# Scan loop of a Mamba layer: three input products made on GpSimd, the sums over states one state later

## The chip, the cores and the metric

One Trainium2 chip, all 8 cores. Every core runs the same program on the batch rolled by its own number and writes the result for one image of the eight, 64 channels of 32x32. The time is that of the slowest core, in microseconds of the device. Three runs of the kernel before are shown, with a median of 195.22 us.

## The reference

Four layers, each `x = x + layer(groupnorm(x))`: a 3x3 windowed attention, a small gate with covariance statistics, a Mamba block, and a pair of expert convolutions. The change touches the Mamba block. There the 64 channels are cut into 4 chunks of 16; per chunk 32 inner channels (so 128 rows for one image) and 16 states n are scanned over the 1024 pixels t:

```
xi  = silu(conv(x_in)) ;  x_dbl = xi @ x_proj      # dt, B (16 states), C (16 states)
dt  = softplus(dt_rank @ dt_proj + dt_b) ;  A = -exp(A_log)
h_n[t] = exp(dt[t] * A_n) * h_n[t-1] + dt[t] * B_n[t] * xi[t]
y[t]   = sum_n h_n[t] * C_n[t] + D * xi[t]
y      = (y * silu(z)) @ out_proj
```

After it come a rotary mix of y, a skip, a layer norm over the channels and a projection.

## The kernel before, in words

All tiles of the block are 128 partitions (4 chunks x 32 inner channels) by T = 1024 pixels in f32. The scan loop runs over the 16 states, and five engines share each state. The order on every engine is written out by hand; engines wait for one another on counting semaphores, and each takes its instructions strictly in the order of the program.

- **TensorE** (`l2_pe`) spreads row n of B and of C over the 32 inner channels by a matmul with a 0/1 matrix. `b_select` writes B into one of two bank pairs (`b_bank`, banks 6 and 7 for even states, 0 and 1 for odd ones), `c_select` writes C into banks 2 and 3. B of states 0 to 2 and C of state 0 come straight from the activations; all others come from `stack`, which holds the rows in three bf16 parts (high, middle, low). SyncE brings the parts there by twelve small transfers (`l2_sync`, L1820), four when each part is ready: C's first eight states, B's first eight, then the others.
- **ScalarE** (`l2_act`) makes the decay `da = exp(dt * A_n)` (`decay`, L1627, a ring of 4) and copies C from PSUM to SBUF (`c_copy`, L1634, a ring of 3, which waits for the read-out three states back).
- **VectorE** (`l2_dve`) multiplies `dtu = dt * xi` by B in place in PSUM (`products`, L1694) and scans (`scan`, L1702).
- **GpSimd** (`l2_pool`) multiplies the scanned state by C (`read_out`, L1712, into `hc`, a ring of 3), in two halves for states 13 and 14. The last state's read-out is VectorE's (`read_last`, L1721).
- **TensorE** again sums hc over the states in banks 4 and 5 (`y_sum`). For states 0 to 12 it adds each 128x128 block transposed (`transposed`, L1509, eight matmuls). Then ScalarE copies the sums to SBUF (`yTs`, tile dtx, L1678), `y_back` transposes them back, and states 13 to 15 are added straight, with hc as the moving operand (L1526, four passes). `IN_T` = 13 is the first straight state.

In iteration n of the loop TensorE issues `b_select(n + 2)`, which waits until scan n is done, `c_select(n + 1)`, which waits for the copy of C of state n, and then `y_sum(n)`, which waits for read-out n. In iteration 13 `y_back` stands ahead of the sum. `pre_pe` (L1470, L1471) puts two products that the norm needs between the last sums. `read_out` also waits for the sum that frees its place in the ring, and `scan` for the read-out that frees its own.

After the loop the sums pass VectorE (L1764), the output projection (L1601, L1603), the rotary mix, the norm and layer 4. L390 are matmuls with no use but to occupy TensorE at the start of the kernel; L695 and L1800 are one-off or attention-stage operations of GpSimd on the same size of tile.

## Time and profile before

| what | value |
|---|---|
| three runs | 198.17, 195.15, 195.22 us; median 195.22 |
| the profiled execution | 195.11 us, span 193.0 on its slowest core (core 6) |
| spans of the eight cores | 191.2 to 193.0 us |
| granted clock, mean of each core | 1.000 on six cores, 0.997 on core 3, 0.996 on core 6 |
| busy, of the span | TensorE 164.2 (85%), VectorE 149.5 (77%), ScalarE 100.3 (52%), GpSimd 88.1 (46%) |
| scan loop | first scan starts at 113.89, last at 166.44 |
| VectorE in the loop | 16 scans, 36.6 us; 16 products, 19.3 us |

A row of a stretch gives its length, the busy us (instructions) of PE, PEld, DVE, ACT and POOL, the granted clock, the DMA share and GB/s. The span runs from the first to the last instruction of that core; the execution's own time adds 2.1 us around it. All times in the rows are microseconds from the start of the span, unless marked ns. In a timeline a row that stands for several instructions gives their number behind an x, and the brackets at its end give the idle time of the engine just before and who ended it. PE is TensorE's matmuls, PEld its loads of weights, DVE VectorE, ACT ScalarE, POOL GpSimd, SP SyncE. The end of a matmul is modelled and can lie a little behind the start of the next.

### The profile page before, as it was taken

What the parts mean: (1) busy time and instruction counts of PE and PEld (TensorE: products, weight loads), DVE (VectorE), ACT (ScalarE), POOL (GpSimd) and SP (SyncE); (2) the same over time, 40 slices, a digit from 0 to 9 for tenths busy, and PEclk for the clock granted to TensorE, in tenths of its full rate; (3) what the DMA queues carried; (4) which work ended last, traced back from release to release, by engine and by line L of the source; (5) the groups of instructions that cost most, each with busy time, mean ns of one, the idle gap of its engine ahead of it and who ended that gap; (6) DMA issues with size and microseconds to landing.
All of it is one profiled execution on the core that took longest, in us unless ns stands there. A gap on an engine that the chain in (4) does not pass through costs nothing. (4 is left out here: it accounts for less than half of the span.)

```text
span 193.0 us, 2821 instructions; the slowest of 8 cores (191.2 to 193.0 us)
## 1 busy us (share of the span) xinstructions
PE 164.2 (85%) x1059; PEld 77.8 (40%) x1059; DVE 149.5 (77%) x230; ACT 100.3 (52%) x164; POOL 88.1 (46%) x59
## 2 busy tenths in 40 slices
PE   0799998999999998989999979866475576999993
PEld 0254543212222225775456332643242334447481
DVE  0668599899999999868532899999999999953701
ACT  2002778799646163252155898785755746703210
POOL 2000029999999159202005504767757667500000
PEclk9999999999999999999999999999999999999998
DMA  5993002700455000000120024000000000000002
GB/s 152 259 288 120 3 0 54 155 15 8 100 112 109 0 0 3 0 3 0 35 79 0 0 59 106 0 3 0 0 0 0 0 0 2 3 0 0 0 0 54
DMA packets 3037, 8.31 MB, mean 43 GB/s; under 512 B 528, under 2 KB 1040, under 8 KB 2704
## 3 DMA queue, kind: packets, MB, share of 16 engines
q1 hardware_dynamic: 2864, 8.01, 16.3%
q8 instruction: 8, 0.13, 0.3%
q10 hardware_dynamic: 160, 0.13, 0.3%
q14 instruction: 5, 0.04, 0.1%
HBM read 4.47 MB, written 0.26 MB: 25 GB/s over the span
## 5 line engine op out<-in xcount | busy, mean ns | idle before, releaser
L1712 POOL TENSOR_TENSOR hc<-hS,cs 128x1024 f32<-128x1024 f32 (+1 forms) x17 | 35.6, 2098 | 23.0 <-ACT cs L1634 10.5
L695 POOL TENSOR_TENSOR ue<-eT,vT 128x1024 f32<-128x1024 f32 x16 | 31.0, 1972 | 26.0 <-DVE ue L980 26.0
L1702 DVE TENSOR_TENSOR_SCAN hS<-da,PS 128x1024 f32<-128x1024 f32 x16 | 36.6, 2287 | 1.5
L882 PE MATMUL PS<-ue,taps 128*32 128x512 f32 x256 | 30.8, 598 | 0.7 <-ACT vT L734 0.7
L1509 PE MATMUL PS<-cst,hc 128*128 128x128 f32 x104 | 14.2, 279 | 15.5 <-POOL hc L1712 15.5
L1634 ACT ACTIVATE cs<-PS 128x1024 f32<-128x1024 f32 x15 | 15.4, 1024 | 14.4 <-PE PS L1503 14.4
L952 DVE TENSOR_TENSOR on<-PS,rdT 128x1024 f32<-128x1024 f32 x16 | 19.4, 1216 | 1.7 <-PE PS L882 1.1
L962 DVE STREAM_TRANSPOSE oTs<-on 128x1024 f32<-128x1024 f32 x16 | 19.9, 1246 | 0.6
L1509 PEld LDWEIGHTS PS<-cst,hc 128*128 128x128 f32 x104 | 11.2, 140 | 21.4 <-POOL hc L1712 21.4
L1694 DVE TENSOR_TENSOR PS<-dtu,PS 128x1024 f32<-128x1024 f32 x16 | 19.3, 1208 | 0.0
L1627 ACT ACTIVATE da<-dt,An 128x1024 f32<-128x1024 f32 x16 | 18.3, 1142 | 0.0
L901 PE MATMUL PS<-oTs,pa 128*64 128x512 f32 x60 | 16.2, 618 | 0.4 <-DVE oTs L962 0.4
L882 PEld LDWEIGHTS PS<-ue,taps 128*32 128x32 f32 x256 | 6.9, 109 | 22.0 <-issue 20.1
L743 ACT ACTIVATE ue<-ue 64x1024 f32<-64x1024 f32 x12 | 12.7, 1056 | 5.5 <-POOL ue L695 5.2
L390 PE MATMUL PS<-x 128*128 128x512 f32 x8 | 7.7, 1120 | 6.0 <-DMA x<-in_x 6.0
L400 PE MATMUL PS<-sel 128*128 128x512 bf16 x43 | 10.6, 379 | 0.0
L702 POOL TENSOR_TENSOR x<-x,ad 128x512 f32<-128x512 f32 x5 | 6.4, 1278 | 6.3 <-ACT ad L757 6.3
L1503 PE MATMUL PS<-stack,sel 96*128 96x512 bf16 x30 | 8.9, 379 | 0.0
L366 ACT ACTIVATE gv<-gv,cst 128x4 f32<-128x4 f32 x2 | 0.6, 298 | 15.2 <-DVE gv L320 15.2
L541 ACT ACTIVATE xT<-PS 128x512 f32<-128x512 f32 x8 | 4.5, 593 | 7.4 <-PE PS L534 7.4
L415 DVE BATCH_NORM_STATS2 st<-x 128x6 f32<-128x512 f32 x4 | 2.7, 680 | 6.8 <-DMA x<-in_x 6.8
L901 PEld LDWEIGHTS PS<-oTs,pa 128*64 128x64 f32 x60 | 3.0, 134 | 12.4 <-DVE oTs L962 9.0
(310 smaller groups left out, 279.7 us busy)
## 6 DMA issues: line engine op xcount, KB each, us to landing
ue<-ue SPq DMA_DIRECT2D x5, 512.0 KB, 4.1
x<-in_x SPq DMA_DIRECT2D x3, 512.0 KB, 6.8
x<-in_x SPq DMA_DIRECT2D x2, 256.0 KB, 8.5
cst<-in_consts SPq DMA_DIRECT2D x1, 512.0 KB, 10.3
rope<-in_rope SPq DMA_DIRECT2D x1, 512.0 KB, 3.4
pb<-in_pack_b SPq DMA_DIRECT2D x1, 414.0 KB, 9.8
sel<-in_select SPq DMA_DIRECT2D x1, 288.0 KB, 10.3
taps<-in_band SPq DMA_DIRECT2D x1, 256.0 KB, 9.4
```

The source lines that it names most:

```text
L695: G.tensor_tensor(*weighted(s, hh), ALU.mult).then_inc(u_pool, 1)
L743: S.activation(ue[64:128, s % U_RING, heads, :], ue[0:64, (s + 1) % U_RING, heads, :], ACT.Copy).then_inc(u_up, 1)
L882: ins = E.matmul(PS[32 * c:32 * c + 32, bank + r, :], taps[:, hh * HH + c, r, :], ue[:, at:at + 2, hh * HH + c, :], start=True, stop=True, ...
L901: ins = E.matmul(PS[64 * b2:64 * b2 + 64, BK_O + blk % 2, :], A["woT"].rearrange("p (a o) -> p a o", a=2)[:, hh, :], o4[:, :, b2, :, :], s ...
L952: V.tensor_tensor(on[:, i % ON_RING, :, :, :].rearrange("p x b d -> p (x b) d"), PS[:, BK_CV[i % CV_RING]:BK_CV[i % CV_RING] + 2, :].rearr ...
L962: V.transpose(oTs[:, i % ON_RING, :, :, :].rearrange("p (e r) b w -> p r e (b w)", r=2), on[:, i % ON_RING, :, :, :].rearrange("p (r e) b ...
L1509: ins = E.matmul(PS[:, BK_Y + i // 4, (i % 4) * P:(i % 4 + 1) * P], a[:, i * P:(i + 1) * P], K["ident"], is_transpose=True, start=(first a ...
L1627: S.activation(da[:, n % RING, :], dt[:, :], ACT.Exp, scale=An[:, n:n + 1]).then_inc(da_done, 1)
L1634: S.activation(cs[:, n % CS_RING, :], banks(BK_Y if n == 0 else BK_C), ACT.Copy).then_inc(cs_ready, 1)
L1694: V.tensor_tensor(banks(b_bank(n)), dtu[:, :], banks(b_bank(n)), ALU.mult).then_inc(bu_done, 1)
L1702: V.tensor_tensor_scan(hS[:, n % RING, :], da[:, n % RING, :], banks(b_bank(n)), 0.0, ALU.mult, ALU.add).then_inc(scan_done, 1)
L1712: G.tensor_tensor(hc[:, n % HC_RING, a], hS[:, n % RING, a], cs[:, n % CS_RING, a], ALU.mult).then_inc(hc_done, 1)
```

## The change

The products of states 7, 10 and 13 are no longer VectorE's. ScalarE copies the 64 rows that hold B out of PSUM as f32 (`xf`) ahead of its copy of the high part; SyncE writes them to a buffer in device memory (`rows_b`) between the transfers of the high and the middle part, and after the last part reads the rows of one state back, each spread over the 32 partitions of its chunk (`bs`, two places). GpSimd multiplies them by dtu (`pool_product`, into `bu`, two places) ahead of its read-outs 5, 7 and 10. For these states ScalarE writes the decay into the PSUM banks that B would have had, once the scan two states back is done, and the scan reads the decays from PSUM and the inputs from SBUF. `b_select` is left out for them, and `c_select` of the state ahead (6, 9 and 12) is done twice into the same banks.

Each sum is issued one state later: iteration n now ends with `y_sum(n - 1)`, and the last two sums follow each other. `hc` has a ring of 4. `IN_T` is 12: the sums of states 0 to 11 are transposed, the copy and the way back stand behind state 11, and states 12 to 15 are added straight. `hp` (the intermediate of layer 4) shares the buffer of `rot`.

```diff
--- before.py
+++ after.py
@@ -193,6 +193,7 @@
 
 
 def program(nc, inp, out):
+    rows_b = nc.dram_tensor("rows_b", (64, T), F32, kind="Internal").ap()
     ctx = ExitStack()
     with ctx:
         def sb(name, shape, dt=F32):
@@ -1302,8 +1303,9 @@
         def sb2(name, shape, dt=F32):
             return l2.enter_context(nc.sbuf_tensor(name, shape, dt))
         RING = 4
-        HC_RING, CS_RING = 3, 3
-        IN_T = 13
+        HC_RING, CS_RING = 4, 3
+        BY_POOL, AHEAD_OF = (7, 10, 13), (5, 7, 10)
+        IN_T = 12
         BK_C, BK_Y, BK_B = 2, 4, (6, 0)
         BK_LC, BK_PJ, BK_LV, BK_YO, BK_IDLE = (6, 0), (7, 1), (4, 5), 2, 2
         BK_C1, BK_C2 = (2, 3), (4, 5)
@@ -1345,11 +1347,14 @@
         hS = sb2("hS", [P, RING, T])
         hc = sb2("hc", [P, HC_RING, T])
         du = sb2("du", [P, T])
+        xf = sb2("xf", [2 * 32, T])
+        bs = sb2("bs", [P, 2, T])
+        bu = sb2("bu", [P, 2, T])
         yTs = dtx
         mix = sb2("mix", [P, SPAN])
         rot = sb2("rot", [P, SPAN])
         xp = sb2("xp", [P, H // 2, WP])
-        hp = sb2("hp", [P, H // 2, W])
+        hp = rot[:, :].rearrange("p (r w) -> p r w", w=W)
 
         rope_ready = sem("rope_ready")
         xo_ready = sem("xo_ready")
@@ -1382,6 +1387,10 @@
         stacked = [sem(f"stacked{k}") for k in range(STACKS)]
         b_full = sem("b_full")
         cs_ready = sem("cs_ready")
+        xf_ready = sem("xf_ready")
+        xf_out = sem("xf_out")
+        bs_in = [sem(f"bs_in{i}") for i in range(2)]
+        bu_pool = sem("bu_pool")
         bu_done = sem("bu_done")
         hc_last = sem("hc_last")
         da_done = sem("da_done")
@@ -1470,6 +1479,10 @@
             E.matmul(PS[:, BK_LC[s], 0:SPAN // 2], K["centre"], pre[:, COLS[s]], start=True, stop=False)
             E.matmul(PS[:, BK_PJ[s], 0:SPAN // 2], wpjc[:, :], pre[:, COLS[s]], start=True, stop=False)
 
+        def by_dve(n):
+
+            return n + 1 - sum(g <= n for g in BY_POOL)
+
         def b_bank(n):
 
             return BK_B[n % 2]
@@ -1480,7 +1493,7 @@
                 eng.wait_ge(dabs_ready, HALVES)
             elif n > 1:
                 eng.wait_ge(scan_done, n - 1)
-            if n >= B_DIRECT and (n % N8 == 0 or n == B_DIRECT):
+            if n == B_DIRECT or n == N8:
                 eng.wait_ge(stacked[B_STACK + n // N8], 16 * PARTS)
             for h in range(HALVES):
                 w, a = ((wB[:, n, :, :], u[:, span(h)]) if n < B_DIRECT else
@@ -1497,7 +1510,7 @@
             elif n > 1:
                 eng.wait_ge(cs_ready, n)
             first = BK_Y if n == 0 else BK_C
-            for h in range(HALVES):
+            for h in (tuple(range(HALVES)) * 2 if n + 1 in BY_POOL else range(HALVES)):
                 w, a = ((wB[:, B_DIRECT + n, :, :], u[:, span(h)]) if n < C_DIRECT else
                         (sel[0:PK, n % N8, :], stack[0:PK, C_STACK + n // N8, span(h)]))
                 ins = E.matmul(PS[:, first + h, :], w, a, start=True, stop=True)
@@ -1519,7 +1532,9 @@
                 transposed(a, False).then_inc(y_sums, 1)
                 return
             for h in range(HALVES):
-                if n < NS - 1:
+                if n < TAIL_HC:
+                    eng.wait_ge(hc_done, n + 1)
+                elif n < NS - 1:
                     eng.wait_ge(hc_done, TAIL_HC + HALVES * (n - TAIL_HC) + h + 1)
                 else:
                     eng.wait_ge(hc_last, h + 1)
@@ -1581,19 +1596,19 @@
             eng.wait_ge(skip_ready, 1)
             eng.wait_ge(z_ready, 1)
             transposed(du, True)
-            y_sum(eng, 0)
             for n in range(1, NS):
-                if 3 < n + 2 < NS:
+                if 3 < n + 2 < NS and n + 2 not in BY_POOL:
                     b_select(eng, n + 2)
                 if n + 1 < NS:
                     c_select(eng, n + 1)
-                if n == IN_T:
+                if n == IN_T + 1:
                     y_back(eng)
-                if n == NS - 2:
+                if n == NS - 1:
                     eng.wait_ge(pre_ready, 1)
                     eng.wait_ge(scan_done, NS - 1)
                     pre_pe(eng, 0)
-                y_sum(eng, n)
+                y_sum(eng, n - 1)
+            y_sum(eng, NS - 1)
 
             pairs = y2[:, :].rearrange("p (t two) -> p t two", two=2)
             for h in range(HALVES):
@@ -1622,6 +1637,10 @@
 
         def decay(eng, n):
 
+            if n in BY_POOL:
+                eng.wait_ge(scan_done, n - 1)
+                S.activation(banks(b_bank(n)), dt[:, :], ACT.Exp, scale=An[:, n:n + 1]).then_inc(da_done, 1)
+                return
             if n >= RING:
                 eng.wait_ge(scan_done, n - RING + 1)
             S.activation(da[:, n % RING, :], dt[:, :], ACT.Exp, scale=An[:, n:n + 1]).then_inc(da_done, 1)
@@ -1654,6 +1673,7 @@
                 eng.wait_ge(dexp_ready, s + 1)
                 S.activation(side(dtm[:, :], s), side(dtm[:, :], s), ACT.Ln, bias=1.0).then_inc(dl_ready, 1)
             eng.wait_ge(xd_ps, HALVES)
+            S.activation(xf[:, :], PS[0:2 * 32, 2:4, :].rearrange("p k n -> p (k n)"), ACT.Copy).then_inc(xf_ready, 1)
             S.activation(xhi[:, :], banks(2), ACT.Copy).then_inc(hi_ready, 1)
             eng.wait_ge(dt_ready, 2)
             eng.wait_ge(an_ready, 1)
@@ -1671,7 +1691,9 @@
                     eng.wait_ge(z_ps, 1)
                     S.activation(sz[:, :], banks(BK_Y), ACT.Copy).then_inc(z_ready, 1)
                     continue
-                if n + 3 < NS:
+                if n + 2 in BY_POOL:
+                    decay(eng, n + 2)
+                if n + 3 < NS and n + 3 not in BY_POOL:
                     decay(eng, n + 3)
                 if n == IN_T:
                     eng.wait_ge(y_sums, IN_T)
@@ -1690,17 +1712,29 @@
 
         def products(eng, n):
 
-            eng.wait_ge(b_full, n + 1)
+            eng.wait_ge(b_full, by_dve(n))
             V.tensor_tensor(banks(b_bank(n)), dtu[:, :], banks(b_bank(n)), ALU.mult).then_inc(bu_done, 1)
 
         def scan(eng, n):
 
             eng.wait_ge(da_done, n + 1)
-            eng.wait_ge(bu_done, n + 1)
+            if n in BY_POOL:
+                j = BY_POOL.index(n)
+                eng.wait_ge(bu_pool, j + 1)
+                decays, inputs = banks(b_bank(n)), bu[:, j % 2, :]
+            else:
+                eng.wait_ge(bu_done, by_dve(n))
+                decays, inputs = da[:, n % RING, :], banks(b_bank(n))
             if n >= RING:
                 eng.wait_ge(hc_done, n - RING + 1)
-            V.tensor_tensor_scan(hS[:, n % RING, :], da[:, n % RING, :], banks(b_bank(n)), 0.0,
-                                 ALU.mult, ALU.add).then_inc(scan_done, 1)
+            V.tensor_tensor_scan(hS[:, n % RING, :], decays, inputs, 0.0, ALU.mult, ALU.add).then_inc(scan_done, 1)
+
+        def pool_product(eng, j):
+
+            eng.wait_ge(bs_in[j % 2], 16 * (j // 2 + 1))
+            if j >= 2:
+                eng.wait_ge(scan_done, BY_POOL[j - 2] + 1)
+            G.tensor_tensor(bu[:, j % 2, :], dtu[:, :], bs[:, j % 2, :], ALU.mult).then_inc(bu_pool, 1)
 
         def read_out(eng, n):
 
@@ -1754,7 +1788,8 @@
             products(eng, 0)
             scan(eng, 0)
             for n in range(1, NS):
-                products(eng, n)
+                if n not in BY_POOL:
+                    products(eng, n)
                 scan(eng, n)
             read_last(eng)
 
@@ -1798,7 +1833,10 @@
             G.tensor_scalar(pre[:, :], pre[:, :], skip[:, 0:1], None, ALU.mult).then_inc(pre_ready, 1)
             eng.wait_ge(u_ready, HALVES)
             G.tensor_scalar(du[:, :], u[:, :], D["d"], None, ALU.mult).then_inc(skip_ready, 1)
+            eng.wait_ge(dtu_ready, HALVES)
             for n in range(NS - 1):
+                if n in AHEAD_OF:
+                    pool_product(eng, AHEAD_OF.index(n))
                 read_out(eng, n)
 
         def l0_sync(eng):
@@ -1814,11 +1852,24 @@
         def l2_sync(eng):
             eng.wait_ge(ap_ps, 1)
             eng.dma_start(rope[:, :, :], inp["rope"]).then_inc(rope_ready, 16)
+            def spread_b(j):
+
+                n = BY_POOL[j]
+                if j >= 2:
+                    eng.wait_ge(bu_pool, j - 1)
+                row = rows_b.rearrange("(k q n) t -> k q n t", k=2, n=N8)[n // N8, :, n % N8, :]
+                eng.dma_start(bs[:, j % 2, :], row.unsqueeze(1).broadcast_to([Q, DI, T])).then_inc(bs_in[j % 2], 16)
             for p, ready in enumerate((hi_ready, mid_ready, xlo_ready)):
+                if p == 1:
+                    eng.wait_ge(xf_ready, 1)
+                    eng.dma_start(rows_b, xf[:, :]).then_inc(xf_out, 16)
                 eng.wait_ge(ready, 1)
                 for k in (C_STACK, B_STACK, C_STACK + 1, B_STACK + 1):
                     eng.dma_start(stack[32 * p:32 * p + 32, k, :],
                                   xparts[p][32 * k:32 * k + 32, :]).then_inc(stacked[k], 16)
+            eng.wait_ge(xf_out, 16)
+            for j in range(len(BY_POOL)):
+                spread_b(j)
 
         def l3_pe(eng):
             own_pe(eng, 3)
```

## Rows read from the trace of the kernel before

**Rows 1.** Stretch: length, busy us (instructions) by engine, clock, DMA share, GB/s.

```profile
150.00:160.00 10.00, 6.17 (x36) 3.50 (x36) 9.73 (x7) 5.68 (x6) 6.55 (x4) 1.00 0.00 0
```

**Rows 2.** Timeline of VectorE (start, us, engine, line): scans 0, 4, 15.

```profile
113.89 2.29 DVE L1702 TENSOR_TENSOR_SCAN hS<-da,PS 128x1024 f32<-128x1024 f32 x1
...
127.94 2.29 DVE L1702 TENSOR_TENSOR_SCAN hS<-da,PS 128x1024 f32<-128x1024 f32 x1
130.14 1.21 DVE L1694 TENSOR_TENSOR PS<-dtu,PS 128x1024 f32<-128x1024 f32 x1
...
166.44 2.29 DVE L1702 TENSOR_TENSOR_SCAN hS<-da,PS 128x1024 f32<-128x1024 f32 x1
168.82 1.28 DVE L1721 TENSOR_TENSOR hc<-hS,PS 128x512 f32<-128x512 f32 x2
```

**Rows 3.** Groups by line, VectorE: count, busy us, mean ns, idle before.

```profile
L1702 DVE TENSOR_TENSOR_SCAN hS<-da,PS 128x1024 f32<-128x1024 f32 x16 | 36.6, 2287 | 1.5
...
L1694 DVE TENSOR_TENSOR PS<-dtu,PS 128x1024 f32<-128x1024 f32 x16 | 19.3, 1208 | 0.0
```

**Rows 4.** Chain that ended last, in order of time: start, us, what.

```profile
160.76 1.11 PE PS L1509 x8
...
161.90 1.03 ACT dtx L1678
...
162.97 1.10 PE PS L1509 x8
164.07 1.72 PE PS L1526 x4
165.79 0.43 PE PS L1503 x2
166.22 0.43 PE PS L1470 x2
...
167.09 1.96 PE PS L1526 x4
...
169.91 1.72 PE PS L1526 x4
```

**Rows 5.** Timeline of GpSimd: read-out 4.

```profile
130.36 2.35 POOL L1712 TENSOR_TENSOR hc<-hS,cs 128x1024 f32<-128x1024 f32 x1 [1.15 <-PE PS L1509]
```

**Rows 6.** Groups by line, GpSimd: other operations of 1024 elements.

```profile
L695 POOL TENSOR_TENSOR ue<-eT,vT 128x1024 f32<-128x1024 f32 x16 | 31.0, 1972 | 26.0 <-DVE ue L980 26.0
...
L1800 POOL TENSOR_SCALAR du<-u,pb 128x1024 f32<-128x1024 f32 x1 | 2.8, 2847 | 0.8 <-ACT u L1648 0.8
```

**Rows 7.** Timeline of ScalarE: high part, decay 0, C's copy 14.

```profile
110.92 1.01 ACT L1657 ACTIVATE xhi<-PS 128x1024 bf16<-128x1024 f32 x1
111.84 1.15 ACT L1627 ACTIVATE da<-dt,An 128x1024 f32<-128x1024 f32 x1
...
162.86 1.03 ACT L1634 ACTIVATE cs<-PS 128x1024 f32<-128x1024 f32 x1
```

**Rows 8.** Timeline of SyncE: transfers of the middle and low part.

```profile
114.45 2.49 SPq L1820 DMA_DIRECT2D stack<-xmid  x4
116.99 2.49 SPq L1820 DMA_DIRECT2D stack<-xlo  x4
```

**Rows 9.** Timeline of TensorE: selection 1 of C; a sum late on.

```profile
119.21 0.60 PE L1503 MATMUL PS<-stack,sel 96*128 96x512 bf16 x2
...
157.26 1.10 PE L1509 MATMUL PS<-cst,hc 128*128 128x128 f32 x8 [1.44 <-POOL hc L1712]
```

**Rows 10.** DMA issues: count, KB each, median us to landing.

```profile
ue<-ue SPq DMA_DIRECT2D x5, 512.0 KB, 4.1
...
stack<-xlo SPq DMA_DIRECT2D x4, 64.0 KB, 2.0
```

**Rows 11.** Stretch behind the last matmul, columns as in rows 1.

```profile
191.00:192.00 1.00, 0.00 (x0) 0.00 (x0) 0.00 (x0) 0.00 (x0) 0.00 (x0) 0.81 0.43 109
```

**Rows 12.** Group of the page, TensorE: the opening matmuls.

```profile
L390 PE MATMUL PS<-x 128*128 128x512 f32 x8 | 7.7, 1120 | 6.0 <-DMA x<-in_x 6.0
```

## The prediction

> **What bounds the kernel now.** Read first the busy time by stretch. In the middle of the scan loop VectorE is busy 9.73 of 10 us, GpSimd 6.55, ScalarE 5.68, TensorE 6.17 at full clock [rows 1]. So VectorE sets the pace of the loop. Its timeline gives the period: scan 4 starts at 127.94 and scan 15 at 166.44, eleven states in 38.50 us, 3.50 each [rows 2]. A period is one scan (2.29 us) and one product (1.21) [rows 3]; from a scan's start to the next product is 2.20, since neighbours overlap a little, and from product to scan 1.30.
>
> Read next the chain that ended last, because the loop's bound is not the tail's [rows 4]. From 160.76 it is on TensorE with one trip over ScalarE: the transposed sum of state 12, the copy of the sums, their way back (1.10), the straight sum of state 13 (1.72), C's selection (0.43), half the prepared product (2 x 0.43, one of its two rows stands), the sum of state 14 (1.96, of which 0.24 is a wait for GpSimd), the other half (0.87) and the sum of state 15, done at 171.63. TensorE is full from there on, so work that VectorE finishes sooner is worth nothing unless this chain starts sooner.
>
> Read last GpSimd: read-out 4 starts at 130.36, 2.42 after scan 4's start, takes 2.35, and 1.15 of idle time lies ahead of it [rows 5]; the eight after it repeat this every 3.50.
>
> **The change, part by part.** *VectorE's three products.* Taking away the product ahead of scans 7, 10 and 13 makes 2.20 from scan to scan in place of 3.50, which is 3.9 us for three. No row shows two scans in a row. 2.20 is the gap behind a scan where nothing is waited for; the other end is 2.38, from scan 15's start to the read-out behind it, which waited for that scan [rows 2]. I take 2.20, since neither new scan needs the one before. With an opening shift of 0.1 (below) scans start at 128.0 (4), 131.5, 135.0, 137.2 (7), 140.7, 144.2, 146.4 (10), 149.9, 153.4, 155.6 (13), 159.1 and 162.6 (15). Scan 15 is 3.8 us earlier.
>
> *GpSimd's three products.* Same shape and type as a read-out, so 2.35; the ends are 1.97 (the attention stage's products of that size) and 2.85 (a one-input pass of it) [rows 5, 6]. Its queue is now: read-out 4, product 7, read-outs 5 and 6, product 10, read-outs 7, 8, 9, product 13, read-outs 10 and 11. Without a wait these begin at 130.5, 132.8, 135.2, 137.5, 139.9, 142.2, 144.6, 146.9, 149.3, 151.6 and 154.0. None waits: by their scans read-outs 6, 8, 9 and 11 could start at 137.4, 143.1, 146.6 and 152.3. So GpSimd is full from 130.5 on, and read-out 11 ends at 156.3, against 127.94 + 24.50 + 2.42 + 2.35 = 157.2 before: only 0.9 of VectorE's 2.5 us survives at that point. The products are in time for VectorE: 135.2, 142.2 and 151.6 against scans at 137.2, 146.4 and 155.6. A spread row of B must be there by 132.8. Its transfer is issued at about 121, and 512 KB took 4.1 us [rows 10], so it is hidden by over 7 us.
>
> *The decays in PSUM.* One more wait, for the scan two states back, sits in ScalarE's queue. Decay 7 starts when scan 5 is done (133.8) and ends at 135.0, decay 8 at 136.0, the copy of C of state 6 at 137.0; read-out 6 is due at 137.5, scan 7 at 137.2. State 10: scan 8 done at 143.0, decays 10 and 11 until 145.2, the copy of state 9 until 146.2, due 146.9. State 13: scan 11 done at 152.2, decays until 154.5, copy 12 until 155.4, due 156.3. All hidden, with 0.5 to 0.9 to spare. A scan from PSUM decays and SBUF inputs is the old one with its sources changed about; I cost it at nothing.
>
> *The tail.* The trip of the sums moves from behind state 12 to behind state 11. Sum 11 starts when read-out 11 is done, 156.35; the copy of the sums starts 1.14 after it (157.5, by 160.76 to 161.90), the copy of C for state 13 another 0.96 later and takes 1.03 (159.5) [rows 4, 7]. C's selection for 14 is in front of the way back on TensorE and waits for that copy, so the way back starts at 159.95. Then without a gap: way back 1.10, sum 12 now straight 1.72, selection 15 0.43, sum 13 1.72, 0.86, sum 14 1.72 (its wait is gone, read-out 14 ends at 164.6), 0.87, sum 15 1.72: 10.14 us, to 170.1. Before it was 171.63. **Gain 1.5 us.** The last read-out on VectorE ends at 166.3, and sum 15 wants it at 168.4: 2.1 us of the 3.9 are left as idle VectorE time. Read-out 13 (159.5 to 162.0) is late by the trip, but wanted at 163.2. All behind 170.1 is as it was, the shared rot and hp buffer too: rot's last reader is far ahead of hp's writer.
>
> *Sums one state later, the ring of four.* The sum of state n-1 is ready when its turn comes, except 7 and 10, behind a late read-out; nothing behind them is urgent (the selections of B for 11 and 14 have over 1.4 us until their products). Three missing selections of B and three doubled ones of C cancel at 0.43 each, and lie in idle time: before, TensorE waited 1.44 in a period [rows 9].
>
> *The opening.* A new ScalarE copy stands ahead of the high part's; such a copy shifts the next by 0.92 (110.92 to 111.84) [rows 7]. Decay 0 then ends at 113.91, scan 0 started at 113.89: cost 0.1. SyncE issued the stacking transfers back to back, 0.62 apiece [rows 8], and gets one more, so the first low part goes out 0.92 + 0.62 = 1.54 later, and selection 1 of C runs at 120.75 in place of 119.21 [rows 9]. ScalarE copies it until 122.4, and read-outs 1, 2 and 3 run one behind the other until 129.5, one us ahead of read-out 4. B's selection 3, whose rows go out one transfer later, runs until 121.9; its product is due at 123.2 (scan 4's start less 3.50 and 1.30). Hidden, with 1.0 and 1.3 to spare. The row transfer itself is half the size of the 4.1 us one and is over before they are wanted.
>
> **Sum.** The profiled execution took 195.11 (span 193.0 and 2.1 around it); less 1.5 is 193.6. The median shown, 195.22, is 0.1 above, so 193.7. Unknowns: products on GpSimd at 1.97 let it wait for scan 9 and give read-out 11's end at 155.6, a gain of 2.2; at 2.85 they put all 1.5 back, gain 0. Pitches 0.03 below the durations, as VectorE shows, give 0.3 more.
>
> *TensorE's clock.* It was at full speed with TensorE 62% occupied and waits of 1.44 us [rows 1, 9], and my sum keeps it there. Now it waits 2.0 us ahead of sum 7 (142.6 to 144.6) and of sum 10 (151.8 to 154.0), and between 151.8 and 159.5 it works 3.5 us of 7.7 (sums 10 and 11, two selections of B, one of C), under half. With TensorE empty at the end, the clock averaged 0.81 in one microsecond [rows 11], so it does fall here. The Trainium skill (TensorE: Matmul & The Clock Gate, section "HAM oscillation — how this bites in real kernels") tells of a kernel that lost its clock again and again because its matmuls waited between bursts; by that rule the loop before should already have been at risk, which the 1.00 does not show, and the time would be the first rival's 198.1 in place of 193.7.
>
> **Rivals.**
> *The clock falls in the thinned stretch.* It decides if the granted clock drops between 151.8 and 159.5. Matmuls of 128x512 in the opening took 1120 ns each [rows 12], four of the same shape in a straight sum 1.72 us together [rows 4], so the lower level costs a factor of two or more. Sum 11, selection 14, way back and sum 12, 4.4 us of the path, would double: 193.7 + 4.4 = 198.1, slower; if it lasts through all 11.7 us to sum 15, 205. For: two idle stretches of 2.0 us. Against: waits of 1.44 in every period never brought it down, and these are single ones. Chance 0.06.
> *GpSimd is slower on the products*, 2.85 each, or a hand-over of 0.15 at all eleven steps: 195.2, no gain, and slower beyond that. Against: the read-out is the same operation. Chance 0.14.
> *GpSimd keeps up after all*, so that only scans bind: read-out 11 could end at 149.9 + 2.42 + 2.35 = 154.7, 1.6 earlier than in my sum: gain 3.1, 192.1. Even this is short of 2%. The full 3.9 (191.3) needs a tail not bound by TensorE, which [rows 4] speak against. Chance 0.08.
> *The opening is late.* If the row copy holds the low part up to 4.1 us in place of 2.0 [rows 10], the selections come 2.1 later: GpSimd starts its full run 1.1 late, gain 0.4, 194.8. Chance 0.12.
> *The change does nothing*, the scans waiting for GpSimd as VectorE once did for its own products: excluded by 2.1 us or more in the queue above, short of a very late transfer. Counted with the clock's slow end, 0.02.
>
> **How the numbers follow.** My forecast, a gain of 0.9 to 2.2, has 0.58. Its time is 193.7. The range takes the late opening, the lame GpSimd and a little beyond the 2.2: 192.4 to 195.6; left out are the clock, the full keeping up and part of the slow products. A measurement here tells about 2%, 3.9 us, from no change. Over 2% faster is below 191.3: 0.03. Over 2% slower is above 199.1: the long fall of the clock and a transfer that is really late, 0.04. Within: 0.93.
>
> **What would show it.** Scans 7, 10 and 13 starting 2.2 behind their forerunners, none waiting for GpSimd; scan 15 near 162.6. GpSimd without idle time from about 130 to 156, where it was busy 6.6 us in 10. Three products at 2.35. The way back starting near 160 behind ScalarE's copy for state 13, and TensorE full from there to sum 15's end near 170.1. VectorE idle about 3 us between its read-out and the gating product. I am wrong if the loop's saving reaches that end in full, if GpSimd's operations exceed 2.4 us, if the way back starts without waiting for that copy, or if the granted clock leaves 1.00 before 189.

## The result, and the profile after

The changed kernel took 196.80 us in the median of 17 runs (195.42 to 199.63), the kernel before 195.63 beside it. The ratio is 1.0047, with a 95% interval of 1.0028 to 1.0065: half a percent slower, where 193.7 and a gain of 1.5 us had been forecast. The loop did become faster, as planned. What took the gain was the clock of TensorE, the first of the rivals. In some runs, whatever the kernel, the cores of one die or of both show a lower clock and the time is longer; the ratios here leave such runs out.

First the row of the granted clock on the changed kernel's page, in 40 slices of the span, in tenths of full speed. Before, it read 9 up to the last slice:

```profile
PEclk9999999999999999999999999999699856999999
```

The slowest core was core 1. Its stretches (length, then busy us of PE, PEld, DVE, ACT and POOL, granted clock, DMA share, GB/s):

```profile
135.00:140.00 5.00, 2.86 (x10) 1.84 (x11) 5.00 (x3) 3.69 (x4) 4.98 (x3) 0.69 0.20 64
...
150.00:155.00 5.00, 2.92 (x16) 1.64 (x14) 4.91 (x3) 3.62 (x5) 5.00 (x3) 0.90 0.00 0
155.00:160.00 5.00, 4.53 (x15) 2.46 (x14) 4.91 (x4) 1.99 (x3) 3.10 (x2) 0.50 0.00 0
160.00:165.00 5.00, 3.87 (x13) 2.78 (x14) 4.53 (x3) 3.84 (x5) 3.85 (x4) 0.57 0.02 5
```

The same stretches on core 7, where the clock came back before the end:

```profile
145.00:150.00 5.00, 4.02 (x17) 2.61 (x17) 4.91 (x4) 2.64 (x3) 5.00 (x3) 0.66 0.00 0
150.00:155.00 5.00, 3.37 (x22) 2.09 (x20) 4.91 (x3) 4.37 (x5) 5.00 (x3) 1.00 0.00 0
155.00:160.00 5.00, 3.40 (x20) 2.05 (x21) 4.91 (x4) 2.96 (x4) 3.63 (x3) 1.00 0.00 2
```

Each core lost clock, at different moments: the level went from 2.4 to 1.2 GHz (1.00 to 0.50 in the records) once or twice between 135 and 164 (two falls on seven cores, one on core 7). On core 1 the second fall covers 154 to 164, where TensorE is on the path. Core 7 has a single one, from 146 to 149, where nothing waits.

VectorE's timeline shows the loop as predicted (core 1; start, us, engine, line; L1730 are the scans). Scan 7 starts 2.21 behind scan 6 and waits for nothing; scan 15 starts 48.58 behind scan 0 (113.76), where it was 52.55 before [rows 2]:

```profile
134.80 2.29 DVE L1730 TENSOR_TENSOR_SCAN hS<-da,PS 128x1024 f32<-128x1024 f32 x1
137.01 2.26 DVE L1730 TENSOR_TENSOR_SCAN hS<-PS,bu 128x1024 f32<-128x1024 f32 x1
...
162.34 2.29 DVE L1730 TENSOR_TENSOR_SCAN hS<-da,PS 128x1024 f32<-128x1024 f32 x1
```

GpSimd works without a break from 130.2 on; a product (L1737) costs what a read-out does [rows 5], 2.35, and the next starts 2.32 later:

```profile
130.22 2.36 POOL L1746 TENSOR_TENSOR hc<-hS,cs 128x1024 f32<-128x1024 f32 x1 [0.43 <-issue]
132.54 2.35 POOL L1737 TENSOR_TENSOR bu<-dtu,bs 128x1024 f32<-128x1024 f32 x1
134.86 4.71 POOL L1746 TENSOR_TENSOR hc<-hS,cs 128x1024 f32<-128x1024 f32 x2
...
151.13 6.97 POOL L1746 TENSOR_TENSOR hc<-hS,cs 128x1024 f32<-128x1024 f32 x3
```

TensorE's timeline on core 1 (L1501 selects B, L1516 selects C, L1522 are transposed sums and the way back, L1541 straight sums):

```profile
133.17 1.04 PE L1522 MATMUL PS<-cst,hc 128*128 128x128 f32 x8
137.14 1.04 PE L1501 MATMUL PS<-stack,sel 96*128 96x512 bf16 x2 [2.93 <-DVE hS L1730]
137.97 1.06 PE L1516 MATMUL PS<-stack,sel 96*128 96x512 bf16 x2
138.83 1.79 PE L1522 MATMUL PS<-cst,hc 128*128 128x128 f32 x8
...
153.53 1.55 PE L1522 MATMUL PS<-cst,hc 128*128 128x128 f32 x8 [1.83 <-POOL hc L1746]
155.50 1.03 PE L1501 MATMUL PS<-stack,sel 96*128 96x512 bf16 x2 [0.42 <-DVE hS L1730]
156.33 1.06 PE L1516 MATMUL PS<-stack,sel 96*128 96x512 bf16 x2
157.18 1.91 PE L1522 MATMUL PS<-cst,hc 128*128 128x128 f32 x8
158.89 1.06 PE L1501 MATMUL PS<-stack,sel 96*128 96x512 bf16 x2
161.13 1.03 PE L1516 MATMUL PS<-stack,sel 96*128 96x512 bf16 x2 [1.18 <-ACT cs L1653]
161.96 1.91 PE L1522 MATMUL PS<-cst,dtx 128*128 128x128 f32 x8
163.66 2.18 PE L1541 MATMUL PS<-hc,cst 128*128 128x512 f32 x4
...
173.15 1.43 PE L1616 MATMUL PS<-y,wop 128*64 128x512 f32 x3
```

Two things are to be seen. From 134.2 to 137.1 TensorE waits 2.93 us for scan 6: sum 4 is done, state 7 has no selection of B, and there is nothing else in its queue. Behind that the same eight matmuls of a sum that take 1.04 at full clock (133.17) take 1.79 (138.83). And at the end the same again, behind a wait of 1.83 for read-out 10 (153.53), in the stretch of the third state without a selection: selection 14 of B 1.03 in place of 0.60, sum 11 1.91, the way back 1.91 in place of 1.10 [rows 4]. The waits ahead of sum 10 are 1.83 to 1.99 on the seven cores whose clock falls there, and 0.68 on core 7.

To compare cores, take the distance from the start of scan 0 to the start of the output projection (L1616, before L1601). Before, it is 57.72 on all eight cores (on core 6 171.62 less 113.89, within the rounding), and the cores differ only in when scan 0 starts (112.2 to 113.9):

```profile
171.62 1.43 PE L1601 MATMUL PS<-y,wop 128*64 128x512 f32 x3
```

After:

| core | 0 | 1 | 2 | 3 | 4 | 5 | 6 | 7 |
|---|---|---|---|---|---|---|---|---|
| way back behind scan 0 | 46.9 | 48.2 | 46.9 | 46.7 | 47.8 | 47.7 | 46.9 | 46.1 |
| projection behind scan 0 | 57.0 | 59.4 | 57.0 | 56.8 | 57.9 | 57.8 | 57.0 | 56.2 |
| granted clock, 150 to 165 | 0.89 | 0.66 | 0.89 | 0.89 | 0.77 | 0.89 | 0.89 | 1.00 |

Core 7, the one with full clock there, has the forecast gain, 57.72 - 56.20 = 1.52 us. Core 1 has lost 1.67 instead. The time is the slowest core's, so one unlucky core out of eight is enough; the profiled execution took 196.25 us. The other executions agree: in each of the 17 the slowest core is one whose mean clock was 0.956 to 0.974, while no core at 0.988 or 0.989 had a span above 191.8 us.

### The profile page after: what moved, and what is told of

It is laid out like the page before. It is cut to its first block and busy times, and to the rows that moved or that the text cites. A ratio compares the mean times of both kernels' runs of the same rounds, so it can differ in the third digit from the quotient of the medians.

```text
span 194.5 us, 2819 instructions; the slowest of 8 cores (190.7 to 194.5 us)
## 1 busy us (share of the span) xinstructions
PE 166.7 (86%) x1055; PEld 81.5 (42%) x1055; DVE 145.7 (75%) x227; ACT 101.1 (52%) x165; POOL 94.7 (49%) x62
## 5 line engine op out<-in xcount | busy, mean ns | idle before, releaser
L1730 DVE TENSOR_TENSOR_SCAN hS<-da,PS 128x1024 f32<-128x1024 f32 x13 | 29.7, 2286 | 1.2
L1522 PE MATMUL PS<-cst,hc 128*128 128x128 f32 x96 | 14.8, 304 | 2.5 <-POOL hc L1746 2.5
L1716 DVE TENSOR_TENSOR PS<-dtu,PS 128x1024 f32<-128x1024 f32 x13 | 15.7, 1207 | 0.0
L1522 PEld LDWEIGHTS PS<-cst,hc 128*128 128x128 f32 x96 | 12.9, 158 | 6.3 <-POOL hc L1746 4.2
L1646 ACT ACTIVATE da<-dt,An 128x1024 f32<-128x1024 f32 x13 | 14.8, 1140 | 0.0
L1516 PE MATMUL PS<-stack,sel 96*128 96x512 bf16 x36 | 11.6, 422 | 3.0 <-ACT cs L1653 1.9
L1501 PE MATMUL PS<-stack,sel 96*128 96x512 bf16 x20 | 7.3, 455 | 6.4 <-DVE hS L1730 6.4
L391 PE MATMUL PS<-x 128*128 128x512 f32 x8 | 5.6, 867 | 6.8 <-DMA x<-in_x 6.8
```

The source lines that it names most:

```text
L1516: ins = E.matmul(PS[:, first + h, :], w, a, start=True, stop=True)
L1522: ins = E.matmul(PS[:, BK_Y + i // 4, (i % 4) * P:(i % 4 + 1) * P], a[:, i * P:(i + 1) * P], K["ident"], is_transpose=True, start=(first a ...
L1646: S.activation(da[:, n % RING, :], dt[:, :], ACT.Exp, scale=An[:, n:n + 1]).then_inc(da_done, 1)
L1716: V.tensor_tensor(banks(b_bank(n)), dtu[:, :], banks(b_bank(n)), ALU.mult).then_inc(bu_done, 1)
L1730: V.tensor_tensor_scan(hS[:, n % RING, :], decays, inputs, 0.0, ALU.mult, ALU.add).then_inc(scan_done, 1)
```

## The experiments

Theory A: the granted clock falls in the stretches that lack B's selection, and what it costs behind scan 12 on the slowest core is the loss. Theory B: the clock is incidental, the loss is GpSimd's backlog and the row traffic. Where a distance of the projection is given, it is that from scan 0's start to the projection's, as above; with full clock and the changed order it is 56.20.

**C selected once.**

```diff
-            for h in (tuple(range(HALVES)) * 2 if n + 1 in BY_POOL else range(HALVES)):
+            for h in range(HALVES):
```

> The changed kernel with C selected once, not twice, ahead of states 7, 10 and 13; all else as changed. Theory A (the granted clock falls in the stretches that lack B's selection, and its price stands in the slowest core's time): TensorE is emptier still by 0.43 us at each of the three places, the clock falls on all cores at the first and third place and stays low longer, mean clock of a core 0.95 to 0.97, ratio to the kernel before 1.005 to 1.015. Theory B (the clock is incidental; the loss is GpSimd's backlog and the row traffic ahead of the chain): 1.005 as the changed kernel, since the path does not pass those selections.

Ratio 1.0063 (1.0018 to 1.0108); the projection starts 56.8 to 59.9 behind scan 0, two cores near 59.9, none at 56.2; mean clocks 0.964 to 0.982. The ratio alone would fit both theories. That no core is left at 56.2 fits A.

**C selected four times.** The edit is the same line with `* 4`.

> The changed kernel with C selected four times, not twice, at those three places (0.87 us more of TensorE at each, ready before ScalarE wants it). Theory A: fewer cores lose clock or for a shorter time, ratio between 0.993 and 1.003, mean clocks above 0.98. Theory B: 1.005, or a little more for the added work.

Ratio 0.9892 (0.9806 to 0.9977). Seven cores at 56.2, one that lost clock behind 150 at 57.7; mean clocks 0.982 to 1.000. The clock still fell on six cores, but on five of them only ahead of 150. The ratio is below the range that I gave.

**C selected six times.** The same line with `* 6`.

> The changed kernel with C selected six times at those three places (1.73 us more of TensorE than the changed kernel at each; the first idle stretch, 134 to 137, shrinks from 2.9 to 1.2 us, those ahead of sums 7 and 10 to under 0.3). Theory A: the clock stays at 1.00 through the loop on nearly all cores, the way back starts 46.0 us and the last sum ends 56.1 us behind the start of scan 0, as core 7 of the changed kernel showed (46.1 and 56.2), ratio 0.992. Theory B: 1.005 or above, more work on a queue that is late anyway.

Ratio 0.9866 (0.9799 to 0.9933), mean clocks 0.998 to 1.000, and the projection at 56.20 or 56.21 on all eight cores, the way back at 46.13 or 46.14. Nothing but useless matmuls was added, and the kernel went from slower than before to faster than before; theory B has no place for that. TensorE's timeline on core 2 (scan 0 at 112.88):

```profile
131.43 2.76 PE L1516 MATMUL PS<-stack,sel 96*128 96x512 bf16 x12 [0.24 <-ACT cs L1653]
134.03 1.04 PE L1522 MATMUL PS<-cst,hc 128*128 128x128 f32 x8
136.27 0.60 PE L1501 MATMUL PS<-stack,sel 96*128 96x512 bf16 x2 [1.20 <-DVE hS L1730]
...
154.63 0.60 PE L1501 MATMUL PS<-stack,sel 96*128 96x512 bf16 x2 [0.89 <-DVE hS L1730]
...
155.50 1.04 PE L1522 MATMUL PS<-cst,hc 128*128 128x128 f32 x8
156.81 0.61 PE L1501 MATMUL PS<-stack,sel 96*128 96x512 bf16 x2 [0.26 <-DVE hS L1730]
158.58 0.60 PE L1516 MATMUL PS<-stack,sel 96*128 96x512 bf16 x2 [1.16 <-ACT cs L1653]
159.02 1.04 PE L1522 MATMUL PS<-cst,dtx 128*128 128x128 f32 x8
...
169.09 1.43 PE L1616 MATMUL PS<-y,wop 128*64 128x512 f32 x3
```

The twelve matmuls of the repeated selection (131.43) leave 1.20 us of waiting ahead of scan 6's end, where it was 2.93, and the sum behind them takes 1.04. The measured 1.3% is more than the 0.8% of 1.52 us, which the interval just holds; the plain medians, 193.23 against 195.18 us, give 1.0%. What lies beyond I take for the draw of when scan 0 starts on the latest core, which was not separated.

**Only state 12's selection repeated.**

```diff
-            for h in (tuple(range(HALVES)) * 2 if n + 1 in BY_POOL else range(HALVES)):
+            for h in tuple(range(HALVES)) * {6: 2, 9: 2, 12: 6}.get(n, 1):
```

> The changed kernel, C selected six times at state 12 alone, twice at 6 and 9 as changed. Theory A, that only a fall from the third place on is paid for: the clock falls between 134 and 150 as in the changed kernel on all cores, stays at 1.00 from 150 on at nearly all, and the projection starts 56.2 behind scan 0, ratio 0.987 to 0.992. Rival: the low clock of the middle of the loop costs as well, projection over 56.5 and ratio above 0.995.

Ratio 0.9909 (0.9874 to 0.9944). The clock between 130 and 150 is 0.83 to 0.91 on every core, between 150 and 165 it is 1.00 on every core, and the projection starts at 56.19 or 56.20 on all eight. So the first fall is free: TensorE is late there, but nothing waits for it.

**The counterpart.** The same line with `{6: 6, 9: 6, 12: 1}`.

> C selected six times at states 6 and 9 but once at 12, the counterpart of g5_fill_third. Theory A: the clock holds until 150 and falls behind it on nearly all cores, the projection starts 56.7 to 59.5 behind scan 0 and differs from core to core, ratio 1.000 to 1.010, as in the changed kernel though the first two falls are gone. Rival: without the two earlier falls the third stretch holds its clock too, 56.2 on all cores and ratio 0.99.

Ratio 1.0042 (0.9991 to 1.0093), clock 0.66 to 0.89 from 150 to 165 and 1.00 from 130 to 150, projection at 56.8 to 59.8. With one selection in place of two the third stretch is here emptier than in the changed kernel (waits of 2.23 to 2.34 us ahead of sum 10 in place of 1.83 to 1.99), and alone it costs as much as the changed kernel lost (59.8 on the worst core, there 59.4); the ratio by itself is not clear of 1. Core 5, which had lost clock once before, from 125.6 to 129.0, shows the wait for read-out 10 with one selection ahead of it, and the sum behind it at 1.97:

```profile
153.60 0.61 PE L1516 MATMUL PS<-stack,sel 96*128 96x512 bf16 x2 [0.24 <-ACT cs L1653]
156.55 1.97 PE L1522 MATMUL PS<-cst,hc 128*128 128x128 f32 x8 [2.34 <-POOL hc L1746]
```

**Two products only.**

```diff
-        BY_POOL, AHEAD_OF = (7, 10, 13), (5, 7, 10)
+        BY_POOL, AHEAD_OF = (7, 10), (5, 7)
```

with C selected six times ahead of both.

> Only the products of states 7 and 10 go to GpSimd, state 13 stays on VectorE with its selection of B; C is selected six times at states 6 and 9. Theory A: the end is gated from scan 12 on (selection of B for 14, sum 11, the copy of the sums, C's copy for 13, way back), and scan 12 starts as early as with three products, so the way back still starts 46.1 us behind scan 0 and the output projection 56.2 behind it, ratio 0.987 to 0.992 as with three products and six selections, though scan 15 starts 49.9 behind scan 0 in place of 48.6. Rival (GpSimd's backlog gates the end, as the prediction had it): read-out 11 ends over 1 us sooner without product 13, and the way back starts 45.1 or less behind scan 0.

Ratio 0.9895 (0.9865 to 0.9926), and 56.19 or 56.20 on all eight cores with the way back at 46.13, though scan 15 starts 49.90 behind scan 0 in place of 48.58. So product 13 bought nothing. The rival falls too: read-out 11 now ends at 155.29, 40.68 behind scan 0 (114.61 on this core) where it was 42.02 with six selections and three products, and yet sum 11 starts at 42.61 as there. TensorE's timeline names what it stood behind, the selection of B that waits for scan 12 (core 5):

```profile
156.35 0.61 PE L1501 MATMUL PS<-stack,sel 96*128 96x512 bf16 x2 [1.59 <-DVE hS L1730]
156.79 0.59 PE L1516 MATMUL PS<-stack,sel 96*128 96x512 bf16 x2
157.22 1.04 PE L1522 MATMUL PS<-cst,hc 128*128 128x128 f32 x8
```

**The order of the sums alone.** `BY_POOL` and `AHEAD_OF` empty, without the copy `xf`, the row transfers and their waits.

> Only the order of the sums is changed (each sum one state later, ring of four, straight from state 12 on, sum trip behind state 11); all sixteen products stay on VectorE, no rows go through device memory, no copy of them, C selected once. By the chain: selection of B for 14 waits for scan 12 (158.2), so sum 11 runs 159.1 to 160.3, C's copy for 13 ends at 162.3, the way back starts at 162.8 in place of 162.97, and one more straight sum (1.72) follows: last sum done at 172.9 in place of 171.6, ratio 1.006, clock 1.00 in the loop. Theory A says the same and adds that this order alone does not bring the clock down, as every state still has its selection of B. Rival: the new order lets TensorE idle in one piece of 1.5 us a state and the clock falls here too, ratio 1.01 or more.

Ratio 1.0063 (1.0026 to 1.0100), clock 1.00 in the loop, and the projection 58.84 behind scan 0 on all eight cores; I had 172.9 - 113.9 = 59.0. The order alone loses 1.1 us: the way back comes 0.3 earlier and carries a further straight sum. The rival's fall of the clock stayed out, though TensorE waits 1.58 in one piece in each state (152.04 to 153.62, say, on core 6).

**The order of the sums undone, six selections.** Sum n in iteration n, `IN_T` = 13, the way back in iteration 13, the prepared product in iteration 14, as before, with three products on GpSimd:

```diff
-        IN_T = 12
+        IN_T = 13
             transposed(du, True)
+            y_sum(eng, 0)
...
-                y_sum(eng, n - 1)
-            y_sum(eng, NS - 1)
+                y_sum(eng, n)
```

> Three products on GpSimd and C selected six times, but the sums in the order of the kernel before (sum n in iteration n, straight from state 13 on, trip behind state 12). By the queues each selection of B waits behind a sum that waits for a late read-out: the selection for 11 comes at 48.5 us after a start of scan 0 taken as 14.0 where its product is due at 48.4, that for 14 is 0.4 late. Theory A: VectorE loses about 0.5 us, the way back starts 47.5 behind scan 0 and carries one straight sum less (8.4 us to the end), the projection starts 55.9 to 56.4 behind scan 0: ratio about 0.99, so the new order of the sums is worth little. Rival: the order is needed, VectorE waits over 1 us at several states and the ratio is 1.00.

Ratio 1.0341 (1.0304 to 1.0377). My number failed by 6.5 us or more: the projection starts 62.9 to 65.5 behind scan 0. VectorE's timeline on core 5 has products that wait for TensorE's L1501, the selection of B, 3.11 us at state 11 and 2.30 at state 14:

```profile
152.26 1.23 DVE L1716 TENSOR_TENSOR PS<-dtu,PS 128x1024 f32<-128x1024 f32 x1 [3.11 <-PE PS L1501]
...
164.12 1.23 DVE L1716 TENSOR_TENSOR PS<-dtu,PS 128x1024 f32<-128x1024 f32 x1 [2.30 <-PE PS L1501]
```

TensorE's timeline on the same core has that selection (151.63) behind the twelve matmuls of C (146.47), which stand behind a sum that waited 2.67 us for its read-out; the twelve ran partly at the low clock (4.44 us, against 2.75 at 160.01 on this core):

```profile
145.54 1.09 PE L1522 MATMUL PS<-cst,hc 128*128 128x128 f32 x8 [2.67 <-POOL hc L1746]
146.47 4.44 PE L1516 MATMUL PS<-stack,sel 96*128 96x512 bf16 x12
150.75 1.04 PE L1522 MATMUL PS<-cst,hc 128*128 128x128 f32 x8
151.63 0.59 PE L1501 MATMUL PS<-stack,sel 96*128 96x512 bf16 x2
```

This run mixed two edits that do not go together, so it was split:

**The order undone, C selected twice as in the change.**

> The sums in the order of the kernel before (sum n in iteration n, straight from state 13 on, trip behind state 12), three products on GpSimd, and C selected twice as in the changed kernel: g3_old_order without the repeats, which there stood ahead of a late sum and of the next selection of B and were themselves held up. Theory C (the old order makes VectorE wait for GpSimd's late read-outs: read-out, sum, selection of B, product): with full clock VectorE loses 0.1 to 0.5 us each at the products of 11 and 14 and up to 2 us more where the clock is low, the projection starts 57 to 60 us behind scan 0, ratio 1.00 to 1.02. Rival (the 7 us of g3 came with the old order itself and not with the repeats): the projection starts over 61.5 behind scan 0, ratio 1.03.

Ratio 0.9978 (0.9941 to 1.0016). The rival falls, most of the excess was the repeats' (62.9 on the core of g3_old_order that kept its clock longest, against 57.4). Four cores kept their clock and have the projection at 57.2 to 57.4; four lost it twice and have 57.6 to 59.0. With full clock the new order is thus worth 1.0 to 1.2 us once the products are on GpSimd, about what it costs without them. But the changed kernel, with the new order, was the slower of the two at the clock that it got.

The four cores that kept their clock did so through waits longer than the 1.83 to 1.99 us ahead of the costly fall in the changed kernel. Core 0, at 1.00 through the loop, has three of 2.66 to 2.67 us, one of them here:

```profile
137.91 1.09 PE L1522 MATMUL PS<-cst,hc 128*128 128x128 f32 x8 [2.67 <-POOL hc L1746]
```

So the length of a single wait does not decide whether the clock falls. What else does was not separated. The order of the sums has a part in it: with the same products and the same doubled selections the old order left four of eight cores at full clock, the new one none.

**The order at the end.** Three products, six selections, sum 11 ahead of the selections of iteration 12, selection 14 of C behind the way back:

```diff
             for n in range(1, NS):
+                if n == IN_T:
+                    y_sum(eng, n - 1)
...
-                if n + 1 < NS:
+                if n + 1 < NS and n != IN_T + 1:
                     c_select(eng, n + 1)
                 if n == IN_T + 1:
                     y_back(eng)
+                    c_select(eng, n + 1)
...
-                y_sum(eng, n - 1)
+                if n != IN_T:
+                    y_sum(eng, n - 1)
```

> All three products, C selected six times, and TensorE's order at the end changed: sum 11 ahead of the selections of iteration 12, the selection of C for 14 behind the way back. By theory A sum 11 starts at read-out 11's end (42.1 behind scan 0 in place of 42.6), the way back waits no more for C's copy and starts 44.5 behind scan 0 in place of 46.1, the selection of C (0.43) joins the path, so the output projection starts 55.0 behind scan 0 in place of 56.2: ratio 0.980 to 0.986. Rival: the end is held by VectorE's last scans or GpSimd's read-outs 13 and 14, and the projection stays at 56.2.

Ratio 0.9790 (0.9747 to 0.9832), which rests on two runs. The same kernel once more:

> The kernel of g2_tail_order once more, whose profile was taken in a disturbed run: three products, C selected six times, sum 11 ahead of the selections, selection 14 of C behind the way back. From g2's undisturbed cores: the way back starts 44.4 and the projection 54.9 behind scan 0 on all eight cores, 1.3 less than with six selections alone and 2.8 less than before, ratio 0.979 to 0.986. Rival: the order opens a new idle stretch ahead of sum 11 (1.2 us) and cores lose clock there, ratio above 0.99.

192.19 us in the median (191.33 to 192.96) against 195.91, ratio 0.9802 (0.9756 to 0.9847). The way back starts 44.37 and the projection 54.87 behind scan 0 on all eight cores, 2.85 less than before. This version beats both kernels. TensorE on core 7 (scan 0 at 113.36): sum 11 starts when read-out 11 is done (155.47), and the way back (157.73) follows the selections without a wait:

```profile
155.47 1.10 PE L1522 MATMUL PS<-cst,hc 128*128 128x128 f32 x8 [1.23 <-POOL hc L1750]
156.40 0.60 PE L1501 MATMUL PS<-stack,sel 96*128 96x512 bf16 x2
156.84 0.59 PE L1516 MATMUL PS<-stack,sel 96*128 96x512 bf16 x2
157.29 0.60 PE L1501 MATMUL PS<-stack,sel 96*128 96x512 bf16 x2
157.73 1.04 PE L1522 MATMUL PS<-cst,dtx 128*128 128x128 f32 x8
```

## Why the prediction was wrong, step by step

- *VectorE's three products*: right. 2.20 from scan to scan, scan 15 3.97 earlier against its scan 0 (3.9 forecast). A scan with decays from PSUM took 2.26 against 2.29.
- *GpSimd's three products*: right in kind and size, 2.35 each. With 2.32 from start to start, read-out 11 ends 42.0 behind scan 0 on a core with full clock, forecast 156.3 - 114.0 = 42.3.
- *The spread rows*: hidden, as said. *The decays in PSUM*: hidden; decay 7 ended 2.3 ahead of its scan.
- *The tail*: the size was right, its gate was not. I let sum 11 start at read-out 11's end. In TensorE's queue it stands behind selection 14 of B, which waits for scan 12, and selection 13 of C: 42.6 behind scan 0, against 42.4. That the two are so near hid the mistake in the number, but not in the reading: product 13 is worthless, and sum 11 ahead of the selections is worth something. At full clock the way back is at 46.14 (forecast 45.96) and the gain 1.52 (forecast 1.5).
- *TensorE's clock*: this is the step that failed: "my sum keeps it there". The prediction named the waits ahead of sums 7 and 10 and took them for harmless. They came out near their forecast size, 1.73 on core 7 ahead of sum 7 and 1.83 to 1.99 ahead of sum 10 (forecast 2.0; its own times for sum 10, 151.8 to 154.0, make 2.2), and on seven cores the clock fell between 152.1 and 155.4, in the stretch 151.8 to 159.5 that the first rival had named. That fall is the one that costs. The prediction also missed the longest wait, 2.93 us ahead of the selection of B for state 8, where sum 4 is long done: it looked at the waits for read-outs, since those are the waits of the kernel before, and did not walk the queue through the first state without a selection. The fall behind that wait costs nothing by itself (g5_fill_third). The doubled selection of C "cancels" the missing one in a sum of busy time; it does not move where the idle time lies.
- The prediction took the 1.00 under waits of 1.44 for a sign that there was room. There was some: waits of 1.58 in each state left the clock at 1.00 (e4_order_alone). The Trainium skill (TensorE: Matmul & The Clock Gate, section "HAM oscillation — how this bites in real kernels") describes a kernel that waits about 3 to 5 us for a transfer between bursts of matmuls and runs the next burst at the lower clock. The kernel before, with 1.44, is no test of that, so the prediction was wrong to hold its 1.00 against the section. The changed kernel's trace agrees that idle pieces can take the clock, on all eight cores (1.00 to 0.50 and back), here with waits of 2.93 us and less.
- *The first rival* had the right mechanism and place, but a chance of 0.06, and its price was too high: 4.4 us if the fall reached sum 12. On core 1 it did, and the price is 59.39 - 56.20 = 3.19. The work up to there did run at about half speed (from the start of the way back to that of sum 12 1.70, on core 7 0.88), but the clock came back at 164.3, 0.6 us into sum 12 (163.66), so that sum cost 0.3 more and not 1.7. On the six other cores that lost clock there it is 0.6 to 1.7. The forecast of one number for the program missed that the fall comes at another moment on each core, while the slowest of eight counts.
- *The late opening* is real but was not the cause: the low part landed 2.2 us after its issue in place of 2.0, and selection 1 of C ran 7.3 behind scan 0 (forecast 6.8) without delaying VectorE. In one core of g7_third_bare that selection waited 2.15 us for the transfer, the clock fell behind it, and scan 15 came 1.0 late (49.60).
- *GpSimd slower*, *GpSimd keeps up*: neither.

The measured 196.8 lies outside 192.4 to 195.6 because the clock's rival was left out of the range.

## What to carry to other kernels

When a change takes matmuls out of a TensorE that is not the bound, walk its queue through every changed step and write down each idle piece, not only the sum of the busy time: here that sum stood still and the clock fell all the same. Then ask which of the pieces lies ahead of work on the path. The longest one here (2.93 us) cost nothing, a shorter one (1.83 to 1.99 us) took the gain. With eight cores judged by the slowest, an event that strikes each core at another moment is priced near its worst case. If the clock is at stake, useless matmuls in the idle piece are cheap (six selections in place of two: no work on the path later, ratio 1.005 to 0.987), but only where the queue behind them is not late.

## What the runs showed of the hardware

- After one wait of 2.93 us in the loop (changed kernel, 134 to 137) the clock was at its lower level on six of the eight cores when the next matmul came (1.04 us for a selection on core 1, in place of 0.60); on the other two it fell later. Waits of 1.58 in each state (the order alone) left it at 1.00 on all cores, and three waits of 2.66 to 2.67 in the loop (old order, two selections) left it at 1.00 on four cores of eight. On core 7 it came back after some 3 us, on core 1 the second time only after 10.
- The distance from scan 0 to the projection repeats to 0.02 us from core to core as long as the clock stays (57.72, 56.20, 54.87), and 56.20 from run to run; only with the old order and two selections did it vary by 0.13 (57.24 to 57.37). The rest of the spread between cores is when scan 0 starts, 111.6 to 114.6 us on cores that kept their clock until then, 114.0 to 115.7 on three that lost it in the opening.
- A f32 scan over 1024 elements costs the same with its first input in PSUM and the second in SBUF as the other way about (2.26 and 2.29), and does not wait for a scan just ahead of it (2.20 from start to start). GpSimd's product beside it stayed at 2.35.
